# Score units in threes, a reordered list of general fills, V one image ahead, images loaded early

### Which function is being tuned?

```python
h = concat([clip(|diag1(img)| + |diag2(img)|, 0, 1), txt])   # two 2x2 difference kernels
q, k, v = split(layernorm(h) @ W_qkv.T + b_qkv)
scores = q @ k.T / 4 - slope[head] * |i - j|
h = h + softmax(scores) @ v @ W_out.T + b_out
x = layernorm(h)
r = relu(x @ (tern(w_fc) * s1).T + gate * (x @ v_.T @ fast_b.T @ u.T))
h = h + (r * r) @ (tern(w_proj) * s2).T
```

### Which lines change?

- Each step runs its three score units one behind the other, and then its general fills one behind the other; `GENERAL` has one list per step, in another order. ScalarE and VectorE take their work in the same order: first the units, then the fills.
- V is computed for the next image (steps 7 and 10 of the iteration ahead) into `v_next`; a DMA copies all of it to `v_sb` near the head of the iteration.
- SyncE loads the image at the head of an iteration and the text apart from it, later; it copies group 0 of q and k before it waits for `proj1` and copies `h_old`.
- GpSimd makes the image tokens earlier, and the low parts of the squares in one run behind them. The squares of ScalarE and their high parts are at the end of steps 9, 11, 12 and 13. The normalizations run as one piece instead of one tile after each unit.

The diff, without semaphore declarations and the start of the program:

```diff
 
 GENERAL = {
-    0: ([("y2", "late")], [("pv3", "prev")], [("v01", "own")]),
-    1: ([("v2", "own")], [("xt0", "next")], [("xt1", "next")]),
-    2: ([("otok3", "prev")], [("mt1", "own")], [("qk0", "next")]),
-    3: ([("ont1", "prev")], [("qk1", "next")], []),
-    4: ([("proj0", "prev")], [("proj1", "prev")], []),
-    5: ([("pv0", "own")], [("mt2", "own")], [("qk2", "next")]),
-    6: ([("otok0", "own")], [("qk3", "next")], [("x2t0", "prev")]),
-    7: ([("x2t1", "prev")], [], []),
-    8: ([("ffn0", "prev")], [("ffn1", "prev")], [("ffn2", "prev")]),
-    9: ([("pv1", "own")], [("mt3", "own")], [("ffn3", "prev")]),
-    10: ([("otok1", "own")], [("ffn4", "prev")], []),
-    11: ([("ont0", "own")], [("ffn5", "prev")], [("ffn6", "prev")]),
-    12: ([("ffn7", "prev")], [], []),
-    13: ([("pv2", "own")], [("mt0", "next")], []),
-    14: ([("otok2", "own")], [("y0", "prev")], []),
-    15: ([], [("y1", "prev")], []),
+    0: [("xt0", "next"), ("pv3", "prev"), ("y2", "late")],
+    1: [("xt1", "next"), ("otok3", "prev")],
+    2: [("mt1", "own"), ("qk0", "next"), ("ont1", "prev")],
+    3: [("qk1", "next"), ("proj0", "prev")],
+    4: [("proj1", "prev"), ("qk2", "next")],
+    5: [("pv0", "own"), ("mt2", "own")],
+    6: [("x2t0", "prev"), ("qk3", "next")],
+    7: [("x2t1", "prev"), ("v01", "next"), ("otok0", "own")],
+    8: [("ffn0", "prev"), ("ffn1", "prev")],
+    9: [("pv1", "own"), ("ffn2", "prev"), ("mt3", "own")],
+    10: [("otok1", "own"), ("ffn3", "prev"), ("v2", "next")],
+    11: [("ffn4", "prev"), ("ffn5", "prev")],
+    12: [("ffn6", "prev"), ("ffn7", "prev")],
+    13: [("ont0", "own"), ("pv2", "own"), ("mt0", "next")],
+    14: [("otok2", "own"), ("y0", "prev")],
+    15: [("y1", "prev")],
 }
 WEIGHTS = {0: ["low_bv"], 1: ["low01"], 2: ["low23"], 3: ["low45"], 4: ["low67"],
            6: ["w1t0"], 7: ["w1t1"], 8: ["w1t2"], 9: ["w1t3"], 11: ["scale2"],
            14: ["w2t0", "w2t1"], 15: ["w2t2", "w2t3"]}
 
...
         v_sb = sb("v_sb", [P, NT, H, 32])
+        v_next = sb("v_next", [P, NT, H, 32])
...
-            def load_tokens(n):
+            def load_images(n):
                 img = x[n, 0]
-                sp.dma_start(imgA[:, :, 0:IMG], img.rearrange("(t p) c -> p t c", p=P)).then_inc(tokens_loaded, 16)
-                sp.dma_start(imgB[:, 0, 0:IMG], img[1:P + 1, :]).then_inc(tokens_loaded, 16)
-                sp.dma_start(imgB[0:112, 1, 0:IMG], img[P + 1:P + 113, :]).then_inc(tokens_loaded, 16)
-                sp.dma_start(imgB[112:127, 1, 0:IMG], img[P + 113:IMG, :]).then_inc(tokens_loaded, 16)
-                sp.dma_start(h_new[0:TXT, 2, :], txt[n]).then_inc(tokens_loaded, 16)
+                sp.dma_start(imgA[:, :, 0:IMG], img.rearrange("(t p) c -> p t c", p=P)).then_inc(images_loaded, 16)
+                sp.dma_start(imgB[:, 0, 0:IMG], img[1:P + 1, :]).then_inc(images_loaded, 16)
+                sp.dma_start(imgB[0:112, 1, 0:IMG], img[P + 1:P + 113, :]).then_inc(images_loaded, 16)
+                sp.dma_start(imgB[112:127, 1, 0:IMG], img[P + 113:IMG, :]).then_inc(images_loaded, 16)
+
+            def load_text(n):
+                sp.dma_start(h_new[0:TXT, 2, :], txt[n]).then_inc(texts_loaded, 16)
 
             def load_weights():
                 sp.dma_start(wqkv_raw, wqkvT.rearrange("(c p) n -> p c n", p=P)).then_inc(qkv_loaded, 16)
...
                 nxt = it + 1
                 if has("own", it):
                     load_max("mt1", 1, it)
+                    step_taken(sp, "v2", it, back=1)
+                    if has("prev", it):
+                        take_wait(sp, "pv3", it)
+                    sp.dma_start(v_sb[:, :, :, :], v_next[:, :, :, :]).then_inc(v_loaded, 16)
+                if has("load", it):
+
+                    wait_alone(sp, tokens_ready, it + 2)
+                    load_images(it + 2)
                 if has("late", it):
 
                     wait_alone(sp, y_summed, it - 1)
                     sp.dma_start(out[it - 2, 0:2 * P, :].rearrange("(t p) d -> p t d", p=P),
                                  y_sb[:, 0:2, :]).then_inc(stored, 16)
                     sp.dma_start(out[it - 2, 2 * P:S, :], y_sb[0:TXT, 2, :]).then_inc(stored, 16)
+                if has("next", it):
+                    if has("own", it):
+                        scores_done(sp, it, 0)
+                    for part, ready in enumerate((high_ready, middle_ready, low_part_ready)):
+                        wait_alone(sp, ready, 2 * nxt + 1)
+                        load_aug(0, part)
                 if has("own", it):
+                    load_max("mt2", 2, it)
 
                     wait_alone(sp, h_bias_ready, it + 1)
                     if has("prev", it):
                     sp.dma_start(h_old[:, :, :], h_bias[:, :, :]).then_inc(h_old_loaded, 16)
                 if has("next", it):
                     if has("own", it):
-                        scores_done(sp, it, 0)
-                    wait_alone(sp, high_ready, 2 * nxt + 1)
-                    load_aug(0, 0)
-                    wait_alone(sp, middle_ready, 2 * nxt + 1)
-                    load_aug(0, 1)
-                if has("own", it):
-                    load_max("mt2", 2, it)
-                if has("next", it):
-                    wait_alone(sp, low_part_ready, 2 * nxt + 1)
-                    load_aug(0, 2)
-                if has("load", it):
-
-                    wait_alone(sp, xn_ready, it + 2)
-                    wait_alone(sp, h_bias_ready, it + 2)
-                    load_tokens(it + 2)
-                if has("next", it):
-                    if has("own", it):
                         scores_done(sp, it, 1)
                     for part in range(3):
                         load_aug(1, part)
+                if has("load", it):
+
+                    wait_alone(sp, xn_ready, it + 2)
+                    wait_alone(sp, h_bias_ready, it + 2)
+                    load_text(it + 2)
                 if has("own", it):
...
             pool.memset(row_max[:, :, :, :], 0.0)
-            pool.memset(v_sb[:, :, :, HD:HD + 1], 1.0)
-            pool.memset(v_sb[:, :, :, HD + 1:32], 0.0)
+            pool.memset(v_next[:, :, :, HD:HD + 1], 1.0)
+            pool.memset(v_next[:, :, :, HD + 1:32], 0.0).then_inc(consts_ready, 1)
             pool.wait_ge(pool_step, 2)
...
-            def image_tokens(n):
+            def sum_edges(n):
 
                 wait_alone(pool, edges_abs, n + 1)
                 pool.tensor_tensor(edges[:, 0, :, :], edges[:, 0, :, :], edges[:, 1, :, :],
                                    ALU.add).then_inc(edges_sum, 1)
+
+            def image_tokens(n):
+
                 wait_alone(pool, edges_sum, n + 1)
                 pool.tensor_scalar(h_new[:, 0:2, :], edges[:, 0, :, :], 0.0, 1.0, ALU.max,
                                    ALU.min).then_inc(tokens_ready, 1)
                     make_rstd(1, it - 1)
                 if has("next", it):
                     low_part(nxt, 0)
+                if has("load", it):
+                    differences(it + 2)
+                if has("next", it):
                     if has("own", it):
 
                         wait_alone(pool, h_old_loaded, it * 16 + 16)
                                        bias_bc[:, 1:2, :].to_broadcast([P, NT, D]),
                                        ALU.add).then_inc(h_bias_ready, 1)
                     rest(nxt, 1)
+                if has("load", it):
+                    sum_edges(it + 2)
+                    image_tokens(it + 2)
                 if has("next", it):
                     low_part(nxt, 1)
                 if has("prev", it):
-                    low_squares(it, 0)
-                if has("load", it):
-                    differences(it + 2)
-                if has("prev", it):
-                    low_squares(it, 2)
-                if has("load", it):
-                    image_tokens(it + 2)
-                if has("prev", it):
-                    low_squares(it, 4)
-                    low_squares(it, 6)
+                    for m in (0, 2, 4, 6):
+                        low_squares(it, m)
                 if has("load", it):
                     make_rstd(0, it + 2)
...
             def body(it):
                 for s in range(STEPS):
                     p, second = s // 2, s % 2
-                    for i, (what, t, k) in enumerate(UNITS[second]):
+                    for what, t, k in UNITS[second]:
                         if what == "exp" and (got := exp_of(it, p)):
                             exps(*got, t, k, second)
-                        for name, part in GENERAL[s][i]:
-                            if has(part, it):
-                                take_general(name, it)
-                        if (s, i) in SQUARE_AT and has("prev", it):
-                            square(it, SQUARE_AT[s, i])
-                        if (s, i) == (10, 2) and has("load", it):
-                            abs_edges(it + 2)
```

(137 more changed lines are left out.)

### What did one profiled run look like?

The page is one execution under the profiler, slowest core; times in us unless marked ns, Lnnn a source line. Parts: engine busy times, 40 slices in busy tenths (PEclk is TensorE's granted clock), DMA queues, the critical chain, the costliest instruction groups (busy, mean ns, idle before and its releaser), DMA issues.

```text
span 2085.2 us, 51263 instructions
## 1 busy us (share of the span) xinstructions
PE 1823.4 (87%) x15606; PEld 1406.9 (67%) x15606; DVE 1417.6 (68%) x2988; ACT 1014.2 (49%) x2401; POOL 755.4 (36%) x594
## 2 busy tenths in 40 slices
PE   1579989998898999989998999999988989998995
PEld 1347767766676776667776767677676767766775
DVE  3767776677677667767767776776776676677652
ACT  1135545555545555554555554455555545555551
POOL 3123333344333334433334443333444333344312
PEclk9679999999999999999999999999999999999997
DMA  3111111111111111111111111111111111111100
GB/s 89 49 43 55 62 55 49 55 57 57 60 60 48 54 52 59 60 58 61 46 50 57 60 61 56 61 47 50 59 58 63 56 59 48 51 59 56 55 26 13
DMA packets 164467, 113.27 MB, mean 54 GB/s; under 512 B 29162, under 2 KB 159772, under 8 KB 164412
## 3 DMA queue, kind: packets, MB, share of 16 engines
q1 hardware_dynamic: 164432, 112.83, 17.3%
HBM read 22.73 MB, written 10.91 MB: 16 GB/s over the span
## 4 chain that ended last, share of the span: by engine, by line
PE 49%; DVE 16%; issue 12%; SPq 11%; ACT 7%; DMA 3%; DVEq 1%; POOL 1%; ACTq 0%; POOLq 0%
PE bank L1051 22%; PE slot L1001 11%; SPq L378 9%; PE bank L1023 9%; DVE row_max L749 6%; PE slot L1003 4%; DMA k_aug<-qk_parts 3%; ACT probsT L594 3%; ACT xT_high L562 1%; ACT o_normT_high L562 1%; SPq L383 1%; PE bank L1061 1%; DVE h_mid L831 1%; DVE relu_T L840 1%; DVE max_rest L778 1%
## 5 line engine op out<-in xcount | busy, mean ns | idle before, releaser
L594 ACT ACTIVATE probsT<-slot 128x333 f32<-128x333 f32 (+1 forms) x1536 | 600.6, 444 | 502.0 <-PE slot L1003 498.7
L749 DVE TENSOR_REDUCE row_max<-slot 128x2 f32<-128x666 f32 (+1 forms) x768 | 647.2, 844 | 153.5 <-PE slot L1003 140.7
L1001 PE MATMUL slot<-k_aug,q_aug 105*128 105x333 bf16 (+1 forms) x1536 | 359.1, 316 | 58.3 <-DMA k_aug<-qk_parts 43.5
L1003 PEld LDWEIGHTS slot<-diagonal,ident_bf 128*128 128x128 bf16 (+1 forms) x3072 | 325.1, 106 | 125.1
L1003 PE MATMUL slot<-diagonal,ident_bf 128*128 128x128 bf16 (+1 forms) x3072 | 407.2, 213 | 0.0
L1001 PE MATMUL slot<-q_aug,k_aug 108*128 108x333 bf16 (+1 forms) x1536 | 353.5, 312 | 36.0 <-DVE row_max L749 31.8
L494 POOL TENSOR_TENSOR qk<-qk,qk_parts 128x666 f32<-128x666 f32 x64 | 92.7, 1448 | 602.3 <-DVE qk_parts L847 602.3
L471 POOL TENSOR_TENSOR act_T_low<-relu_T,act_T_high 128x666 fp32r<-128x666 f32 x128 | 205.0, 1602 | 257.8 <-DVE act_T_high L880 257.8
L1023 PE MATMUL bank<-probsT,v_sb 128*32 128x333 f32 (+1 forms) x3072 | 245.8, 452 | 2.8 <-DVE w1T_low L656 1.6
L1001 PEld LDWEIGHTS slot<-k_aug,q_aug 105*128 105x128 bf16 (+1 forms) x1536 | 116.6, 106 | 160.0 <-issue 108.9
L1051 PE MATMUL bank<-x2T_high,w1T_high 128*128 128x334 f32 x512 | 185.0, 361 | 42.7 <-DVE relu_T L840 28.9
(11 more groups left out here) (122 smaller groups left out, 3183.6 us busy)
## 6 DMA issues: line engine op xcount, KB each, us to landing
q_aug<-qk_parts SPq DMA_DIRECT2D x768, 41.6 KB, 2.2
k_aug<-qk_parts SPq DMA_DIRECT2D x768, 41.6 KB, 2.2
h_old<-h_bias SPq DMA_DIRECT2D x32, 384.0 KB, 2.7
imgA<-x_dram SPq DMA_DIRECT2D x32, 256.0 KB
out_dram<-x SPq DMA_DIRECT2D x32, 256.0 KB
imgB<-x_dram SPq DMA_DIRECT2D x32, 128.0 KB
imgB<-x_dram SPq DMA_DIRECT2D x32, 112.0 KB
h_new<-txt_dram SPq DMA_DIRECT2D x32, 77.0 KB
```

What stands on the lines that cost most here:

```text
L594: last = act.activation(probsT[0:rows(t), h % RING, t, :], slot[k][0:rows(t), i, 0:S], ACT.Exp, scale=slope(h))
L749: dve.tensor_reduce(row_max[0:rows(t), (p // 2) % 2, t, 2 * (p % 2):2 * (p % 2) + 2], slot[k][0:rows(t), :, 0:S], AX.X, ALU.max).then_inc( ...
L1001: pe.matmul(slot[k][0:rows(t), i, 0:S], lhs, rhs, start=True, stop=False)
L1003: last = pe.matmul(slot[k][0:rows(t), i, here], ident_bf[0:rows(t), 0:rows(t)], diagonal[0:rows(t), int(what == "exp"), 0:rows(t)], start= ...
```

### What were the times without the change?

| | |
|---|---|
| time, median of 3 runs | 2087.69 us (2086.32 to 2088.88) |
| the profiled execution's own time | 2087.03 us |
| its span in the profile | 2085.2 us |
| mean granted TensorE clock | 0.978 |
| VectorE (DVE) busy | 1417.6 us (68%) |
| ScalarE (ACT) busy | 1014.2 us (49%) |
| GpSimd (POOL) busy | 755.4 us (36%) |
| DMA moved | 113.27 MB, 54 GB/s |
| DMA to `q_aug`, `k_aug` | 768 each, 41.6 KB, 2.2 us to landing |
| DMA `h_old` from `h_bias` | 32, 384.0 KB, 2.7 us to landing |

### Faster or slower?

New time over old: 1.0158, so slower.

The change made the kernel slower: 2119.43 us median of 4 runs (2116.46 to 2121.87), against 2087.01 us before (2082.45 to 2088.88). The ratio is 1.0158, 95% interval 1.0136 to 1.018.

What follows compares the result with a forecast made beforehand. TensorE was taken as the bound, 1823.4 of 2085.2 us busy. From 2087.7 us, 43 and 30 us of waits and 42 us of gaps came off and 43 us of new waits came back: 2016 us, range 1965 to 2075.

Steps and rivals of the forecast that it cites:

- The waits that were to go: Two TensorE waits, for the k_aug copies and for the bank otok holds, expected to go: 43 us and 30 us off.
- The wait for the copies into k_aug: PE waits for group 0's copies in 31 iterations, 43.5 us in total; SyncE's earlier first six copies take off 43 us.
- The wait for the bank behind o_norm: Bank that otok holds until VectorE has made o_norm, 24.2 + 17.3 us; more matmul work between takes off 30 us.
- The gaps between fills: On TensorE 21 of 37 fills per image follow another; 17 save an estimated 0.08 us each in 31 iterations, 42 us.
- New waits give part back, 1.4 us an iteration: New waits at xt0, y0, a third fill's bank and the score slots add 43 us in all.
- The other side: VectorE takes banks only behind maxima and whole normalizations; PE waits 5 us more in 31 iterations, about 2128 us; slower 0.12.
- The V copy is off the path: The V copy is issued behind mt1 of step 2 and pv0 needs it in step 5; no time was charged.

### Why was the prediction wrong?

**The outcome.** The forecast was 2016 us (1965 to 2075), and the kernel took 2119.43 us. The main cause is a stop of TensorE once in each iteration: 3.66 us in front of the transpose of the normalized x (x2t0), in all 28 iterations looked at. At or behind it the granted clock is 0.50, for some 3.4 us in 22 of them and some 6.8 us in six, which adds about 1.5 us of TensorE's time on average. Together that is about 5.2 us in an iteration of 61.9 us, against some 4.2 us won elsewhere. The stop comes of two orders of work that the change made. On TensorE x2t0 now stands right behind the units of step 6, ahead of otok0 and qk3. On VectorE the normalization of x runs whole, ahead of the maxima of step 6, which free the score slots. With only the two names qk3 and x2t0 swapped the changed kernel took 2092.29 us. With the transposes behind otok0, qk3 and v01 it took 2120.29 us, with only the normalization moved behind the maxima 2126.51 us, with both 2037.91 us, and with otok0's bank emptied ahead of the normalization as well 2022.98 us. The last is 3.1% faster than the kernel before (ratio 0.969, interval 0.967 to 0.971), with threes, V copy and moved DMAs all in place.

**The waits that were to go: right in kind, and their sum by the help of others.** Per iteration, from 700 to 1950 us, the waits of TensorE before were 5.2 us (104.7 us in 20 iterations); after, without the wait for x, they are 2.4 us (48.6 in 20). The wait for the copies into k_aug (1.25 us) went wholly. The wait for the bank behind o_norm fell only from 1.35 to 0.78 us. These two are 1.8 us an iteration, where the forecast took off 43 + 30 us in all, 2.4 us an iteration. The rest of the fall came from waits that it hadn't counted: the one for relu_T (0.96 us), and the one for score slots behind the maxima (0.88 us), which it had expected to grow. Of the new waits that it named, the one for xn came to 0.5 us and the one for the last low squares to 0.5 us.

**The gaps between fills: right.** The forecast was 42 us, from 17 fills at 0.08 us in 31 iterations. With the slow clock in it the gain can't be seen in the changed kernel: TensorE is busy for 55.6 us in an iteration before and 55.7 us after. In the mended kernel of 2022.98 us, which has the fills in groups too, an iteration whose clock stays at 1.00 has TensorE busy for 54.2 us. The difference to 55.6 us is 1.4 us an iteration, some 45 us in 31. The difference to 55.7 us is the 1.5 us of slow clock.

**"New waits give part back, 1.4 us an iteration": the step that failed.** It counted waits at xt0, y0, third fills and slots, and left out x2t0, where 3.66 us of wait and 1.5 us of slow clock arose. The chain from the end of proj1 to the normalized x is hardly longer than before (8.9 us after, 8.3 us before). But TensorE now comes to x2t0 5.5 us behind proj1. Before it came 9.0 us behind it, and x had then been ready for 0.7 us. It had lost what covered the chain: otok0, qk3 and one unit, about 1.8 us of work, now stand elsewhere; two short waits (0.15 and 0.72 us) went; and the gaps that the grouping saved came off too. In the kernel before, with x2t0 moved ahead of otok0, qk3 and two units and nothing else changed, TensorE waited 2.57 us for x, where it had waited 0.73 us for a bank, and the kernel took 2102.83 us, 0.9% more. A gain in front of a wait that ends at a fixed point of another engine is no gain: TensorE only arrives earlier.

**The other side was named, with a time close to the measured one partly by luck.** The forecast gave 2128 us for the case that VectorE takes banks only behind its maxima and whole normalizations, with 5 us more wait. The place was right; in place of 5 us of wait the runs show 3.66 us of wait and 1.5 us of slow clock, and some 4.2 us won in an iteration where it had 3.7 us (115 us in 31). Its chance of 0.12 was too low: the timeline before shows x ready only 0.7 us before TensorE comes to x2t0, and the change moves about 1.8 us of work out of that stretch.

**The clock was left out.** The kernel before ran at 1.00 in its steady part; the changed one at 0.97. At 0.50 a qk fill takes 1.82 us in place of 0.92 us. A kernel with the same grouped fills but both orders mended had it fall in 13 of 28 iterations, and these took 59.95 us, the others 59.27 us. The Trainium skill, in "TensorE: Matmul & The Clock Gate" (What's actually happening), says that the default state is the throttled one and that activity releases it. By that rule an idle stretch can cost twice, once as idle time and once behind it; the trace agrees, with 0.50 behind the 3.66 us gap.

**GpSimd beside VectorE.** A tile of x takes 1.17 us while GpSimd works on qk_parts and the image differences, and a tile of xn, the same operation on the same shape, 0.41 us. With the differences moved out of the way, x took 1.95 instead of 3.49 us and the gap fell to 2.1 us. This part adds 1.5 us, but before it was there too (a median of 1.13 us a tile); and that kernel took 2140.52 us, because ScalarE then waited for the differences. In the kernels with both orders mended the normalization starts later, overlaps less of GpSimd's work and takes 2.75 and 1.94 us; what part of their gain this is, no run set apart. The Trainium skill, in "GPSIMD Engine Reference" (1. Specifications), says that GpSimd's SBUF interfaces are shared with VectorE, and that there is contention with VectorE's instructions in a 2-port perf mode or with two SBUF inputs. The trace agrees on the contention; no run here told the mode apart.

**The V copy is off the path: right.** It lands after 4.1 us and stands in front of no wait of TensorE. The kernel with all orders mended keeps it.

**What stays open.** The last kernel still waits 2.0 us an iteration for the bank of v01, in the same stretch of VectorE, and its clock still falls in 10 of 28 iterations. Why it falls in these and not in the others, behind the same wait, no run shows. The changed kernel is 32 us slower than the one before, and its longer iteration (61.89 against 61.07 us) makes some 24 us of that; the rest lies in the start and the end. The three times forecast for the mended kernels (1930, 1984, 1955 us) were all too low, because each time the next thing that VectorE held stopped TensorE. How short that stretch can be made wasn't tried.

### What carries over to other kernels?

When a bound engine is made faster, look up every place where it meets the end of a chain on other engines, and sum the work that its own order leaves in front of that place; here the stop at that place (3.66 us and 1.5 us of slow clock an iteration) cost more than the gaps (1.4 us) and waits (2.8 us) saved. On the engine that empties buffers, a long run such as a whole normalization belongs behind the short operations that free slots and banks, and both orders may have to be mended together: here the fills moved alone gave 2120 us, the normalization moved alone 2127 us, and both 2038 us. When a gap of some microseconds appears on TensorE, read the granted clock behind it before pricing it.

### What did the runs show of the hardware?

- The length of a gap alone did not say whether the clock falls. It stayed at 1.00 behind a wait of 2.57 us in 27 of 28 iterations (the kernel before with x2t0 early). It fell behind 2.70 us in all 28 (qk3 and x2t0 swapped), behind 1.96 us in 13 of 28 (both orders mended) and behind 2.06 us in 10 of 28 (otok0's bank emptied first as well). Behind one and the same wait of 3.66 us it was low for some 3.4 us in 22 iterations of the changed kernel and for some 6.8 us in six.
- GpSimd slows with VectorE too: in the changed kernel its addition of epsilon on 128x3 elements took 1.04 to 1.16 us in all 30 cases in which VectorE's cast of 128x666 elements from fp32 to bf16 ran beside it, and some 0.24 us beside VectorE's maxima alone. In the kernel before it never met the cast and took 0.24 us in the median, 0.65 us at most.
